# Attention outputs stored undivided with channels on partitions; experts on tiles of 256 rows

**Profiler page.** How to read it: one execution, slowest core, us unless ns; L and a number is a source line. 1 busy time by engine, 2 the same in 40 slices (tenths; PEclk the granted TensorE clock), 3 DMA queues, 4 the chain that set the end, 5 groups by cost and what they waited for, 6 DMA issues and landing times. The chain is left out here.

```text
span 2514.7 us, 43821 instructions
## 1 busy us (share of the span) xinstructions
PE 1999.8 (80%) x13288; PEld 1295.3 (52%) x13289; DVE 1548.0 (62%) x4509; ACT 1056.8 (42%) x2514; POOL 394.6 (16%) x469
## 2 busy tenths in 40 slices
PE   5888579999999879449999999976009999999800
PEld 3444245555555456225555555555007778788600
DVE  3888567777877345148777777446434444444379
ACT  0112126666666623106666666721224334333300
POOL 0000001111111144011111111100670000000072
PEclk9999859999999989759999999987559999999955
DMA  2555575555555056565555444032671111111172
GB/s 112 168 170 163 156 150 113 111 113 113 111 113 103 12 186 216 181 133 133 156 156 157 138 117 119 11 113 92 230 255 41 38 40 39 38 38 39 52 238 75
DMA packets 227671, 297.80 MB, mean 118 GB/s; under 512 B 90784, under 2 KB 168608, under 8 KB 226000
## 3 DMA queue, kind: packets, MB, share of 16 engines
q1 hardware_dynamic: 217168, 263.43, 38.1%
q0 software_dynamic: 8064, 26.42, 3.0%
q10 hardware_dynamic: 2304, 6.29, 1.2%
HBM read 183.65 MB, written 111.15 MB: 117 GB/s over the span
## 5 line engine op out<-in xcount | busy, mean ns | idle before, releaser
L1769 ACT ACTIVATE a_p<-a_st 128x512 f32<-128x512 f32 (+3 forms) x1536 | 680.6, 495 | 399.4 <-PE a_st L1804 385.5
L1698 DVE CUSTOM_DVE_ANT_0 a_kept<-a_r,mask 128x128 f32<-128x128 f32 (+3 forms) x1024 | 455.2, 485 | 146.8 <-PE a_r L1786 146.7
L1804 PE MATMUL a_st<-a_q,a_k 98*128 98x512 f32 (+3 forms) x1536 | 525.8, 383 | 17.7 <-DMA a_q<-a_mrow 6.2
L1786 PE MATMUL a_r<-a_k,a_q 96*128 96x512 f32 (+3 forms) x1536 | 453.8, 374 | 106.8 <-DMA a_k<-k_high 98.2
L1804 PEld LDWEIGHTS a_st<-a_q,a_k 98*128 98x128 f32 x1536 | 282.6, 189 | 238.5 <-ACT a_p L1769 176.2
L1786 PEld LDWEIGHTS a_r<-a_k,a_q 96*128 96x128 f32 x1536 | 292.2, 199 | 186.3 <-DMA a_k<-k_high 99.0
L1701 DVE TENSOR_REDUCE a_mx<-a_r 128x1 f32<-128x512 f32 x512 | 329.2, 685 | 84.4 <-PE a_r L1786 80.3
L1823 PE MATMUL a_o<-a_p,a_v 128*32 128x512 f32 (+3 forms) x3072 | 338.0, 513 | 0.0
L1680 POOL TENSOR_SCALAR_AFFINE_SELECT a_p<-a_p 128x512 f32<-128x512 f32 x256 | 162.3, 634 | 947.0 <-ACT a_p L1769 947.0
L1210 PE MATMUL ex_h<-ex_xh,w_high 128*128 128x128 f16 x1152 | 247.0, 226 | 0.2
L1210 PE MATMUL ex_h<-ex_xl,w_high 128*128 128x128 bf16 x1152 | 239.8, 220 | 0.0
(11 more groups left out here) (179 smaller groups left out, 2347.3 us busy)
## 6 DMA issues: line engine op xcount, KB each, us to landing
a_q<-q_high SPq DMA_DIRECT2D x240, 128.0 KB, 3.4
a_k<-k_high SPq DMA_DIRECT2D x240, 128.0 KB, 3.6
sw<-w_dram SPq DMA_DIRECT2D x16, 1024.0 KB
a_k<-k_low SPq DMA_DIRECT2D x120, 128.0 KB, 3.7
a_q<-q_low SPq DMA_DIRECT2D x120, 128.0 KB, 3.8
sorted_rows<-a_zeros POOLq DMA_DIRECT2D x8, 1152.0 KB, 6.0
ex_xc<-sorted_rows SPq DMA_DIRECT2D x72, 128.0 KB, 2.0
expert_rows<-ex_yc SPq DMA_DIRECT2D x72, 128.0 KB, 1.7
```

What stands on the lines that cost most here:

```text
L1698: nc.vector.tensor_tensor_reduce(kept[:, n % BANKS, 0:width], scores, mask[:, 512 - width:512], 1.0, 3 * MASKED, ALU.add, ALU.max, best).t ...
L1769: nc.scalar.activation(prob[:, h, u % KEPT, 0:width], ps_st[s % 3][:, 0:width], ACT.Exp, scale=scale / copies).then_inc(p_ready, 1)
L1786: return nc.tensor.matmul(ps[e][:, 0:width], part_of(0, g, h, 0, depth)[:, qt * P:(qt + 1) * P], part_of(1, g, h, 0, depth)[:, k0 * P:k0 * ...
L1804: nc.tensor.matmul(ps_st[s % 3][:, 0:width], part_of(1, g, h, 0, depth + 2)[:, j * P:(j + 1) * P], part_of(0, g, h, 0, depth + 2)[:, q0:q0 ...
```

**Starting point.**

| stretch (from the span's start) | length | PE busy | DVE busy | ACT busy | POOL busy | clock |
|---|---|---|---|---|---|---|
| attention 1, 290 to 870 | 580 | 529.72 | 416.21 | 351.23 | 88.34 | 0.94 |
| between, 885 to 1010 | 125 | 107.71 | 65.93 | 41.70 | 57.70 | 0.94 |
| attention 2, 1080 to 1640 | 560 | 529.61 | 411.00 | 350.05 | 91.02 | 0.95 |
| behind attention 2, 1680 to 1760 | 80 | 58.45 | 52.64 | 16.48 | 0.00 | 0.75 |
| routing and scatter, 1760 to 1890 | 130 | 0.67 | 46.40 | 30.36 | 85.31 | 0.50 |
| experts, 1890 to 2395 | 505 | 485.19 | 222.16 | 193.70 | 8.28 | 0.99 |
| combine, 2395 to 2515 | 120 | 0.00 | 104.80 | 4.75 | 56.85 | 0.50 |

**Reference program.**

```
att = softmax(where(causal, einsum('bhqd,bhkd->bhqk', q, k) * scale, -inf))
y   = einsum('bhqk,bhkd->bhqd', att, v) -> (b, t, 256) @ w_out + bias      # 16 heads of 16 channels
x1  = x + layernorm(y);  n1 = layernorm(x1);  q, k, v of the second attention = n1 @ w_qkv
h   = layernorm(n1 + o @ w_o) * g1 + b1                                     # o: second attention
probs = softmax(h @ wg);  top 2 of 8 experts, renormalised
h1  = gelu(h @ w1[e] + bb1[e]);  y = h1 @ w2[e] + bb2[e]                    # 256 -> 1024 -> 256
out = x1 + layernorm(layernorm(h + weighted sum of y) * g2 + b2)
```

**Modification.** The attentions store their output as it leaves the product with the values: channels on partitions, undivided, each head as 32 rows of 512 queries of which row 16 is the sum. The turn on TensorE and the division on VectorE in the attention go. The two stages behind the attentions load the channels, and the sums broadcast to the 16 channels of their head; VectorE takes the reciprocal of the broadcast sums and multiplies; their turn on TensorE and ScalarE's copy go. The experts work on 40 tiles of 256 rows in place of 72 of 128; the first product's PSUM and the gelu's output are no longer doubled over tiles, the second product is done in two halves of 128 rows, with its terms in another order.

```diff
+R = 2 * P
+TILES = 2 * TT * P // R + E
 EPS = 1e-5
...
+                    for cc in range(CC):
+                        heads = os[c, cc * H // CC:(cc + 1) * H // CC]
+                        sp.dma_start(oc[:, c % 2, cc, :], heads[:, 0:HD, :]).then_inc(o_in[c % 2], 16)
+                        sp.dma_start(sums[:, c % 2, cc, :], heads[:, HD, :].unsqueeze(1).to_broadcast([H // CC, HD, CH])).then_inc(sums_in[c % 2], 16)
...
+            def take_oT(c):
+                k = c % 2
+                dve.wait_ge(o_in[k], 16 * CC * (c // 2 + 1))
+                dve.wait_ge(sums_in[k], 16 * CC * (c // 2 + 1))
+                if c > 0:
+                    dve.wait_ge(oT_ready, CC * c)
+                    dve.wait_ge(y_ready, 2 * c)
+                nc.vector.reciprocal(shares[:, :, :], sums[:, k]).then_inc(shares_ready, 1)
+                dve.wait_ge(shares_ready, c + 1)
+                for cc in range(CC):
+                    nc.vector.tensor_tensor(oT[:, cc, :], oc[:, k, cc, :], shares[:, cc, :], ALU.mult).then_inc(oT_ready, 1)
+
...
+            take_oT(0)
             for c in range(2):
+                take_oT(c + 1)
                 take_y(c)
...
+                if c + 3 < chunks:
+                    take_oT(c + 3)
...
-            def turn_o(c):
-                pe.wait_ge(o_in[c % 2], 16 * (c // 2 + 1))
-                if c > 0:
-                    pe.wait_ge(oT_ready, CC * c)
-                if c >= 3:
-                    pe.wait_ge(nT_ready, CC * (c - 2))
-                turn(oc[:, c % 2], turned)
-
...
+                heads = os[bass.ds(2 * b + half, 1)].rearrange("a h e q -> (a h) e q")
+                for cc in range(CC):
+                    mine = slice(cc * H // CC, (cc + 1) * H // CC)
+                    sp.dma_start(oc[:, half, cc, :], heads[mine, 0:HD, :]).then_inc(o_in[half], 16)
+                    sp.dma_start(sums[:, half, cc, :], heads[mine, HD:HD + 1, :].to_broadcast([H // CC, HD, CH])).then_inc(sums_in[half], 16)
...
+            def take_oT(b, half, first):
+                ck = 2 * b + half
+                dve.wait_ge(o_in[half], 16 * CC * (b + 1))
+                dve.wait_ge(sums_in[half], 16 * CC * (b + 1))
+                if not first:
+                    dve.wait_ge(oT_ready, CC * ck)
+                    dve.wait_ge(y_ready, 2 * ck)
+                nc.vector.reciprocal(shares[:, :, :], sums[:, half]).then_inc(shares_ready, 1)
+                dve.wait_ge(shares_ready, ck + 1)
+                for cc in range(CC):
+                    nc.vector.tensor_tensor(oT[:, cc, :], oc[:, half, cc, :], shares[:, cc, :], ALU.mult).then_inc(oT_ready, 1)
+
             def begin(b, half, first):
                 ck = 2 * b + half
+                take_oT(b, half, first)
                 dve.wait_ge(n_in[half], 16 * (b + 1))
                 for k in range(2):
...
-                pe.wait_ge(o_in[half], 16 * (b + 1))
-                if beyond_first_batch(b):
-                    pe.wait_ge(hT_ready, CC * (ck - 1))
-                for cc in range(CC):
-                    for j in range(NT):
-                        last = nc.tensor.transpose(ps_t[cc][:, j * P:(j + 1) * P], oc[:, half, j, cc * P:(cc + 1) * P], ident)
-                    last.then_inc(turned, 1)
...
-    ps_x = t.psum("ex_x", [P, CC, P])
-    ps_h = [[t.psum(f"ex_h{n}{k}", [P, HALF, P]) for k in range(2)] for n in range(2)]
-    ps_y = [t.psum(f"ex_y{n}", [P, C]) for n in range(2)]
-    xc = t.sbuf("ex_xc", [P, 2, C])
-    xh = t.sbuf("ex_xh", [P, 2, CC, P], FP16)
-    xl = t.sbuf("ex_xl", [P, 2, CC, P], BF16)
...
-                            last = nc.tensor.matmul(ps_h[par][half][:, f, :],
+                            last = nc.tensor.matmul(ps_h[half][:, f, :],
                                                     w1s[w][:, bass.ds(e, 1), cc, fc * P:(fc + 1) * P].rearrange("p a f -> p (a f)"),
                                                     a[:, par, cc, :], start=(n == 0), stop=(n == len(terms) - 1))
...
-                for half in range(2):
-                    pe.wait_ge(al_ready, 2 * i + half + 1)
-                    for f in range(HALF):
-                        fc = half * HALF + f
-                        for n, (w, a) in enumerate(((0, ah), (0, al), (1, ah))):
-                            last = nc.tensor.matmul(ps_y[par][:, :], a[:, par, fc, :],
+                pe.wait_ge(al_ready, 2 * (i + 1))
+                for s in range(SUB):
+                    for fc in range(FC):
+                        for n, (w, a) in enumerate(((0, ah), (1, ah), (0, al))):
+                            last = nc.tensor.matmul(ps_y[par][:, s, :], a[:, par, fc, s * P:(s + 1) * P],
                                                     w2s[w][:, bass.ds(e, 1), fc, :].rearrange("p a n -> p (a n)"),
...
-            def normalise(g, qc):
-                n = event_of_output[g, qc]
-                dve.wait_ge(r_ready, n + 1)
-                o = ps_r[n % BANKS].rearrange("p (q h e) -> p q h e", q=4, h=4)
-                if g > 0:
-                    dve.wait_ge(r_free, event_of_output[g - 1, qc] + 1)
-                nc.vector.reciprocal(recip[:, qc], o[:, :, :, HD]).then_inc(recip_ready, 1)
-                dve.wait_ge(recip_ready, 2 * g + qc + 1)
-                if g > 0:
-                    dve.wait_ge(stored[qc], 16 * g)
-                nc.vector.tensor_tensor(ob[:, qc], o[:, :, :, 0:HD], recip[:, qc].unsqueeze(3).to_broadcast([P, 4, 4, HD]), ALU.mult).then_inc(
-                    r_free, 1)
-
...
-                    act.wait_ge(r_ready, event_of_output[g - 1, qc] + 1)
+                    act.wait_ge(stored[qc], 16 * g)
...
-            def turn_output(g, qc):
-                n = event_of_output[g, qc]
-                pe.wait_ge(o_taken, 2 * g + qc + 1)
-                pe.wait_ge(r_free, n + 1 - BANKS)
-                for q in range(4):
-                    last = nc.tensor.transpose(ps_r[n % BANKS][:, q * P:(q + 1) * P], oT[:, qc, q * P:(q + 1) * P], ident)
-                last.then_inc(r_ready, 1)
...
-    os = internal("attended", [2 * B, P, NT, C])
+    os = internal("attended", [2 * B, H, 2 * HD, CH])
```

More of the change, by code:

```diff
@@ L26 @@
 TT = B * T // P
-TILES = 2 * TT + E
+R = 2 * P
+TILES = 2 * TT * P // R + E
 EPS = 1e-5
@@ L522, in between_attentions @@
     ps_p = [t.psum(f"mi_p{n}", [P, CH]) for n in range(4)]
-    oc = t.sbuf("mi_o", [P, 2, NT, C])
+    oc = t.sbuf("mi_o", [P, 2, CC, CH])
+    sums = t.sbuf("mi_sums", [P, 2, CC, CH])
+    shares = t.sbuf("mi_shares", [P, CC, CH])
+    shares_ready = t.sem("mi_shares_ready")
     xc = t.sbuf("mi_x", [P, 2, NT, C])
@@ L536, in between_attentions @@
     vt = t.sbuf("mi_v", [P, 2, NT, C])
-    names = ("turned", "oT_ready", "y_ready", "y_used", "nT_ready", "n_turned", "p_ready", "hi_ready", "lo_ready", "v_ready", "v_used",
+    names = ("oT_ready", "y_ready", "y_used", "nT_ready", "n_turned", "p_ready", "hi_ready", "lo_ready", "v_ready", "v_used",
              "yn_ready", "x1_ready", "n1_ready")
-    turned, oT_ready, y_ready, y_used, nT_ready, n_turned, p_ready, hi_ready, lo_ready, v_ready, v_used, yn_ready, x1_ready, \
+    oT_ready, y_ready, y_used, nT_ready, n_turned, p_ready, hi_ready, lo_ready, v_ready, v_used, yn_ready, x1_ready, \
         n1_ready = (t.sem("mi_" + n) for n in names)
     stats_done, var_ready, std_ready, rstd_ready = ([t.sem(f"mi_{n}{k}") for k in range(2)] for n in ("stats", "var", "std", "rstd"))
-    o_in, x_in, x1_left, n1_left, v_left = ([t.sem(f"mi_{n}{k}") for k in range(2)] for n in ("o_in", "x_in", "x1_left", "n1_left", "v_left"))
+    o_in, sums_in, x_in, x1_left, n1_left, v_left = ([t.sem(f"mi_{n}{k}") for k in range(2)] for n in ("o_in", "sums_in", "x_in", "x1_left", "n1_left", "v_left"))
     out_left = [[t.sem(f"mi_out_left{r}{k}") for k in range(2)] for r in range(4)]
@@ L556, in load_o @@
                     if c >= 2:
-                        sp.wait_ge(turned, CC * (c - 1))
-                    sp.dma_start(oc[:, c % 2], os[c]).then_inc(o_in[c % 2], 16)
+                        sp.wait_ge(oT_ready, CC * (c - 1))
+                    for cc in range(CC):
+                        heads = os[c, cc * H // CC:(cc + 1) * H // CC]
+                        sp.dma_start(oc[:, c % 2, cc, :], heads[:, 0:HD, :]).then_inc(o_in[c % 2], 16)
+                        sp.dma_start(sums[:, c % 2, cc, :], heads[:, HD, :].unsqueeze(1).to_broadcast([H // CC, HD, CH])).then_inc(sums_in[c % 2], 16)
             def load_x(c):
@@ L724, in _ @@
                     high(c, r)
-                if c + 3 < chunks:
-                    take_oT(c + 3)
                 if c >= 2:
@@ L787, in values @@
                         last.then_inc(v_ready, 1)
-            turn_o(0)
             project(0)
-            turn_o(1)
             project(1)
-            turn_o(2)
             for c in range(chunks):
@@ L798, in _ @@
                 queries_and_keys(c)
-                if c + 3 < chunks:
-                    turn_o(c + 3)
                 values(c)
```

(93 more changed lines are left out.)

11 lines of the change are left out of this document (removed).

**Forecast.** It took TensorE to bound attentions, experts and the stage between the attentions, and TensorE and VectorE alternately the stage behind them. +80 + 50 - 55 - 28 = +47 us gave 2565 us, 80% between 2525 and 2600.

**Outcome.** Slower: a run takes 2.3% more time than it did.

The changed kernel takes 2577.02 us (median of 4 runs, 2574.16 to 2579.77) against 2518.12 us: a ratio of 1.0233, 95% interval 1.0215 to 1.0251, slower by 59 us. The profiled execution has a span of 2575.1 us, 60.4 us more than before.

| stage | before, us | after, us | difference |
|---|---|---|---|
| projections, to attention 1's first scores | 327.6 | 326.8 | -0.8 |
| attention 1 | 547.1 | 537.6 | -9.5 |
| between the attentions | 169.8 | 217.6 | +47.8 |
| loading for attention 2 | 53.0 | 51.3 | -1.7 |
| attention 2 | 547.8 | 542.5 | -5.3 |

The account below looks back on a forecast made before the run.

Parts of the forecast that it names:

- The price of the reciprocal: In the stages behind both attentions: VectorE's reciprocal of 1024 columns, at about 6 ns a column, takes some 6.5 us a chunk.
- The counter-case: Wide reciprocal near one column a nanosecond; both stages lose only some 10 us, kernel about 2445 us; chance of faster 0.10.
- Behind the second attention: Stage after attention 2: division ahead of projection on in-order VectorE ends their overlap; 21 us a chunk, eight times +10, +80 us.
- Both halves of the argument: Behind attention 2: VectorE's division adds about 7.9 us a chunk, and its place ends the overlap with the projection.
- Between the attentions: Stage between the attentions: VectorE's 66 busy us grow by 63 and it waits for GpSimd; +50 us with the serial start.
- the delayed inversion: Between the attentions: a later inversion makes VectorE wait for GpSimd as well; part of the +50 us, no size of its own.
- the serial start: Between the attentions: a start without overlap, included in the +50 us, no size of its own.
- The experts: Experts' stage: 40 tiles of 256 rows at about 5.25 + 5.25 + 0.4 us instead of 72 of 6.9 us, -55 us.
- The rows taken for the old first product: Experts' stage before the change: profile rows giving the first product 3.81 us for 48 matmuls of 128 columns.
- The output turns: In the attentions: each of 64 output turns takes 0.66 us of TensorE, partly overlapped; removing them gives -28 us.

**Why the prediction held, and where a term was off.**

The change stored the attentions' output undivided and moved its division to the stages behind them; it also gave the experts tiles of 256 rows. The forecast was 2565 us; the kernel took 2577.02. The main cause of the slowdown is the division on VectorE: a reciprocal of 128x1024 per chunk, 6.54 us, issued ahead of the projection that needs it. With the sixteen reciprocals left out and all else kept, the kernel took 2496.3 us in place of 2577.02, faster than the 2518 us before the change.

- **The price of the reciprocal**, extrapolated from 16 and 32 columns to "some 6.5 us" for 1024, was right: 6.52 to 6.55 us. The straight line through the two narrow ones (258 and 353 ns) gives 6.2 us, so 6.5 was also a fortunate rounding up. The counter-case, a wide reciprocal at one column a nanosecond, is refuted by the same rows. The Trainium skill, "VectorE: DVE Perf Modes", section "First, the fixed hardware budget", says that the reciprocal is an iterated division with a repeat count of 8; the trace fits that, with 6.4 ns a column against some 1.2 ns for an addition of 1024 columns (1.23 us), though no run counts the repeats.
- **Behind the second attention** the forecast was 21 us a chunk, +80 us, for the division's length and for the overlap lost by its place ahead of the projection in VectorE's list. Measured: 20.55 us and +80.7 us. Both halves of the argument were confirmed: without the reciprocals a chunk took 13.8 us; with the reciprocals kept, but the division and its loads moved a chunk earlier so that projection and layer norm overlap, 15.3 us and 2536.24 us for the kernel; without the reciprocals and with multiply and loads moved as well, the stage was back at 103.2 us, against 103.6 before the change.
- **Between the attentions** the forecast was +50 us by VectorE's longer list, the delayed inversion and the serial start, with no sum behind it. Measured: +47.8 us, VectorE's round 22.8 us in place of 15.0. That it came so close is partly luck: in the two other profiles that keep the same code here and the reciprocals, the stage took 209.1 and 215.3 us, against 217.6 in the changed kernel and 169.8 before. Leaving the reciprocals out gave back 31 us (186.6 us; 192.8 and 191.7 in the two other profiles without them). The step on GpSimd explains little: VectorE waited 5.7 us a round for it with the reciprocals and without them, and some 4 us before the change. Of the other 17 us in the first of these, some 6 come ahead of the first chunk's layer norm and some 11 are two waits ahead of a multiply, by the kernel's list for late loads; the longer rounds (16.2 us in place of 15.0) cost some 6 more, and a shorter end gives as much back. No run moved the loads or VectorE's steps in this stage.
- **The experts** were forecast at 10.9 us a tile and -55 us. The tile took 10.92 us, the stage lost 50.4 us. The forecast's sum has a slip: 72 tiles of 6.9 us less 40 of 10.9 are 61 us, not 55. From 61 to 50, 5 us are the old tile (491.6 us over 72 tiles are 6.83), 1 us the new one, and some 4 us filling and draining the pipeline; that the 55 lies nearer is luck. The rows taken for the old first product left out its first three matmuls: in that tile it took 4.08 us, not 3.81, which the sum doesn't use. With the tiles of 256 rows alone in the old kernel the stage took 441.1 us and the kernel 2476.18 us.
- **The output turns** in the attentions were forecast at -28 us; this is the step that missed. I took 0.44 us for each of the 64 turns, partly overlapped out of 0.66, and no row gave that share. In steady state a group of four heads became 0.75 us shorter for two turns, 0.37 us each, or 24 us for 64. At the ends still less arrived: attention 1 became 9.5 us shorter and attention 2 only 5.3. In attention 1 the granted clock rose later: in the 10 us from 366 on it was 1.00 before and 0.79 after, and the first group ended 1 us late, though the stage had begun 0.8 us sooner. In the last group of attention 2 the clock fell (view by stretches after; columns: PE, PEld, DVE, ACT, POOL busy, granted clock, DMA share, GB/s):

```profile
1645.00:1650.00 5.00, 4.62 (x28) 2.13 (x32) 0.00 (x0) 2.98 (x10) 1.27 (x2) 0.68 0.13 52
1650.00:1655.00 5.00, 5.00 (x21) 1.88 (x22) 0.00 (x0) 2.36 (x5) 0.64 (x1) 0.50 0.01 3
1655.00:1660.00 5.00, 5.00 (x20) 2.25 (x23) 0.00 (x0) 4.45 (x9) 0.00 (x0) 0.50 0.13 52
...
1670.00:1677.00 7.00, 5.35 (x49) 2.35 (x48) 0.00 (x0) 3.40 (x11) 1.91 (x3) 1.00 0.00 0
```

TensorE ran at half clock for some 20 us there, and the last group of attention 2 took 30.3 us against 24.7 before. The changed attentions don't always end so: in the profiles of the five runs that keep their code this group took 23.9 to 25.1 us. So some 6 us of the changed kernel's profiled time are this fall; its cause stays open.

Sum of the forecast: +47 us; of the profiles: +60.4; the missing 13 us are the turns (some 13 us less gain) and the experts (5 us), less some 4 us in small terms.

**What to carry to other kernels.**

When work moves from one engine to another, price it by its new shape: a division of 16 columns a row was cheap, the same division with sums broadcast over 16 channels has 64 times the columns in each instruction, 16 times in all, and costs 6.4 ns for each. Then look where it stands in the new engine's list: ahead of the step that another engine waits for, it costs its length and the overlap; moved earlier, its loads must move too, or the wait only changes its name. So a reciprocal seems to belong where it is narrow, before the broadcast; no run here tried that in the new layout.

**What the runs showed of the hardware.**

The experts' gain doesn't come from the columns, as two matmuls of 128 at their best pace (55.6 ns each) cost what one of 256 does (109 ns). In the kernel before (timeline of TensorE) the first product of every second tile begins at 55.6 ns a matmul and then takes 0.24 us for every three, with a gap ahead of the first of each three; in the tiles between it takes 0.24 us for three from the start:

```profile
2106.48 0.22 PE L1210 MATMUL ex_h<-ex_xh,w_high 128*128 128x128 f16 x1
...
2107.76 0.22 PE L1210 MATMUL ex_h<-ex_xh,w_low 128*128 128x128 f16 x1
2107.89 0.23 PE L1210 MATMUL ex_h<-ex_xh,w_high 128*128 128x128 f16 x1
...
2108.14 0.23 PE L1210 MATMUL ex_h<-ex_xh,w_high 128*128 128x128 f16 x1
...
2108.38 0.23 PE L1210 MATMUL ex_h<-ex_xh,w_high 128*128 128x128 f16 x1
```

```profile
L1210 PEldq FUSED_REGOPS  x1152: 46/46/51, 1891.1 to 2374.8; - x192
L1210 PEldq ALU_OP  x1152: 32/32/36, 1891.2 to 2375.0; - x192
```

With 256 columns every matmul takes 109 ns from first to last, with one such pair of computations for every three as before, and no gap is seen. The larger tiles have a price: 40 of them hold 10240 rows where 72 held 9216, so four tiles of 10.92 us are padding that the old tiles did not have. That the address computations are the gap is argued from their place and count; no run isolates it. The Trainium skill, "TensorE: Matmul & The Clock Gate", section "Back-to-back issue gap", gives about 81 ns for sustained matmuls of 128 columns with their weight loads and about 56 ns for isolated ones. The trace shows both paces within one tile, 80 and 55.6 ns, and a weight load for each matmul at either, so here the faster one is not kept to isolated matmuls; at 256 columns it shows 109 ns with a weight load for each.
